# Top-32 attention: masks on VectorE alone, GpSimd's sums after a unit's last mask, row counts added up by TensorE

**Trace summary.** How to read it: one execution, slowest core, us unless ns; L and a number is a source line. 1 busy time by engine, 2 the same in 40 slices (tenths; PEclk the granted TensorE clock), 3 DMA queues, 4 the chain that set the end, 5 groups by cost and what they waited for, 6 DMA issues and landing times. The chain is left out here.

```text
span 3227.4 us, 60397 instructions
## 1 busy us (share of the span) xinstructions
PE 2547.5 (79%) x24642; PEld 1716.6 (53%) x24642; DVE 1600.9 (50%) x3412; ACT 1041.9 (32%) x1271; POOL 1068.3 (33%) x549
## 2 busy tenths in 40 slices
PE   7587777543276587687999999999999589898588
PEld 3245444321242465245777677677665357777356
DVE  4979787925622345113544444454451445454442
ACT  3555555510302021102434333433442123333111
POOL 0768676820000010001666566556566100000000
PEclk8566766566577799789999999999999589999689
DMA  3001121000000100012010000001000200000342
GB/s 106 1 30 50 36 73 38 2 13 18 1 20 26 41 2 2 28 28 47 2 31 11 2 21 21 2 11 31 1 2 1 80 1 3 3 3 3 158 177 111
DMA packets 63445, 99.69 MB, mean 31 GB/s; under 512 B 8199, under 2 KB 48922, under 8 KB 58828
## 3 DMA queue, kind: packets, MB, share of 16 engines
q1 hardware_dynamic: 62988, 95.77, 9.6%
q0 software_dynamic: 192, 0.13, 0.0%
HBM read 94.76 MB, written 1.05 MB: 30 GB/s over the span
## 5 line engine op out<-in xcount | busy, mean ns | idle before, releaser
L1823 POOL TENSOR_TENSOR ctx_total<-ctx_total,ctx_pT 128x1024 f32<-128x1024 f32 x240 | 564.6, 2352 | 350.8 <-ACT ctx_pT L2020 349.0
L1986 DVE TENSOR_REDUCE ctx_tops<-ctx_sc 128x1 f32<-128x512 f32 x512 | 329.4, 686 | 275.7 <-PE ctx_sc L1911 271.4
L2020 ACT ACTIVATE ctx_pT<-ctx_work 128x1024 f32<-128x1024 f32 x256 | 261.9, 1023 | 541.9 <-PE ctx_work L1870 537.4
L1842 PE MATMUL ctx_acc<-ctx_pT,ctx_v 128*64 128x256 f32 x2048 | 277.5, 392 | 1.2 <-DVE ctx_o_all L1974 1.1
L1870 PE MATMUL ctx_work<-ctx_qT,ctx_kT 64*128 64x256 f32 x2048 | 264.3, 378 | 0.0
L513 DVE MAX8 topk_cand<-topk_s 128x8 f32<-128x128 f32 x1024 | 226.5, 280 | 30.4 <-ACT topk_s L697 29.9
L1870 PEld LDWEIGHTS ctx_work<-ctx_qT,ctx_kT 64*128 64x128 f32 x2048 | 196.8, 189 | 34.0
L428 PE MATMUL topk_work<-topk_kT,topk_qT 32*128 32x512 f32 x512 | 210.2, 932 | 0.0
L1898 PEld LDWEIGHTS ctx_proj<-ctx_wv,ctx_ctxR 64*128 64x128 f32 x3072 | 191.1, 189 | 19.6 <-DVE ctx_v L1998 13.1
L1898 PE MATMUL ctx_proj<-ctx_wv,ctx_ctxR 64*128 64x128 f32 x3072 | 195.5, 274 | 7.0 <-DVE ctx_v L1998 4.8
L1884 PE MATMUL ctx_proj<-ctx_ctxR,ctx_wk 64*128 64x256 f32 x1536 | 191.7, 383 | 4.1 <-ACT ctx_kTb L2026 3.2
(11 more groups left out here) (612 smaller groups left out, 4473.4 us busy)
## 6 DMA issues: line engine op xcount, KB each, us to landing
moe_w<-in_moe_w_dram SPq DMA_DIRECT2D x32, 1024.0 KB, 7.6
topk_ctxc<-in_ctxT_dram SPq DMA_DIRECT2D x64, 192.0 KB, 3.0
topk_ctx<-in_ctx_dram SPq DMA_DIRECT2D x4, 3072.0 KB, 13.5
ctx_ctxR<-in_ctxT_dram SPq DMA_DIRECT2D x64, 192.0 KB, 3.8
mlp_w<-in_L_xattn_W_dram SPq DMA_DIRECT2D x2, 1024.0 KB
branches_vw<-in_lat_ws_dram SPq DMA_DIRECT2D x1, 1536.0 KB, 6.7
branches_v<-in_lat_ww_dram SPq DMA_DIRECT2D x1, 1536.0 KB, 14.3
keep_x<-in_x_dram SPq DMA_DIRECT2D x1, 1024.0 KB, 5.3
```

Source lines behind the costliest of these rows:

```text
L1823: ins = nc.gpsimd.tensor_tensor(sums, sums, p, ALU.add)
L1842: ins = nc.tensor.matmul(acc[H2[e], 0:T], v[:, slot, g, e * CD:(e + 1) * CD], pT[:, s % PS, e, j, :], start=(g == 0), stop=(g == KT_N - 1))
L1986: nc.vector.tensor_reduce(tops[:, k, w // TPB:w // TPB + 1], sc[:, (2 * w + e) % 3, :], X, ALU.max).then_inc(max_free, 1)
L2020: nc.scalar.activation(pT[:, s % PS].rearrange("p e j t -> p e (j t)"), work[:], ACT.Exp).then_inc(p_ready, 1)
```

**Old kernel.**

| | us |
|---|---|
| median of 3 runs | 3218.17 (3217.49 to 3220.67) |
| the profiled execution | 3229.21, span 3227.4 |
| TensorE busy | 2547.5 (79%) |
| VectorE busy | 1600.9 (50%) |
| ScalarE busy | 1041.9 (32%) |
| GpSimd busy | 1068.3 (33%) |

**Computes.**

```python
scores = jnp.einsum('bthd,bghd->bhtg', Q, K) / np.sqrt(DH)
scores = jnp.where(vision_mask[:, None, None, :], scores, -jnp.inf)
topv, topi = jax.lax.top_k(scores, K_TOP)          # K_TOP = 32
probs = jax.nn.softmax(topv, axis=-1)
attn = jnp.zeros_like(scores).at[bi, hi, ti, topi].set(probs)
attn_mean = attn.mean(axis=1)                      # over the 4 heads
V = x_vision @ Wv
c_t = jnp.einsum('btg,bgd->btd', attn_mean, V)
```

**Modification.** All 8 masks of a unit go to VectorE. GpSimd starts on a unit only after its last mask, and does join and sum quarter by quarter; the last unit's joins and sums are done by VectorE. The check's row counts are added up over the partitions by four small TensorE matmuls against a column of ones (`count_up`), and VectorE compares the one total instead of reducing, transposing and reducing. On TensorE, `count_up(w)` stands at the end of each unit's program, behind the scores of unit w+1 and, in an even unit, behind `attend`. The `attend` steps and ScalarE's exponentials are spread between the score rounds.

```diff
-        DVE_B = 1
+        A_LINKS, B_LINKS = 2, 3
 # GpSimd
-                for u in range(UNITS):
-                    if u % 2:
-                        for c in range(4):
-                            pool.wait_ge(masked, 4 * u + c + 1)
-                            sa = slot(u, 0)[:, quarter(c)]
+                for u in range(UNITS - 1):
+
+                    pool.wait_ge(masked, 8 * u + 8)
+                    for c in range(4):
+                        sa = slot(u, 0)[:, quarter(c)]
+                        if u % 2:
                             nc.gpsimd.tensor_tensor(sa, sa, slot(u - 1, 0)[:, quarter(c)], ALU.add).then_inc(joined, 1)
-                        pool.wait_ge(joined, 4 * (u // 2) + 4)
-                    pool.wait_ge(sound, u + 1)
-                    if GQ:
-                        keep(u, 0)
-                        for n in range(1, GQ):
-                            keep(u, n)
-                            weigh(u, n - 1)
...
-                        weigh(u, GQ - 1)
-                    for c in range(0 if DVE_B else 2, 4):
-                        add(u, c)
+                            pool.wait_ge(joined, 4 * (u // 2) + c + 1)
+                        nc.gpsimd.tensor_tensor(sa, sa, slot(u, 1)[:, quarter(c)], ALU.add).then_inc(added, 1)
                     pool.wait_ge(added, 4 * u + 4)
 # TensorE
+                def count_up(u):
+                    pe.wait_ge(checked, u * (A_LINKS + B_LINKS) + 2 * A_LINKS)
+                    if u:
+                        pe.wait_ge(checked, u * (A_LINKS + B_LINKS))
+                    for k in range(4):
+                        ins = nc.tensor.matmul(acc[0:1, DV:DV + 1], ones_col[:], reach[:, k:k + 1],
+                                               start=(k == 0), stop=(k == 3))
+                    ins.then_inc(counted, 1)
...
                     else:
-                        scores(w + 1, range(6))
-                        attend(g, [0, 1])
+                        scores(w + 1, range(4))
+                        attend(g, [0, 1, 2])
+                        scores(w + 1, range(4, 6))
+                        attend(g, [3, 4])
                         scores(w + 1, range(6, SC))
-                        attend(g, range(2, TU + 1))
+                        attend(g, range(5, TU + 1))
+                    count_up(w)
 # VectorE: the check's five steps become one
-                    dve.wait_ge(checked, u * (A_LINKS + B_LINKS) + A_LINKS + k)
-                    if k == 2:
-                        ins = v.tensor_reduce(total[:, 0:1], reach[:], X, ALU.add)
-                    elif k == 3:
-                        ins = v.tensor_scalar(fail[:, 0:1], total[:, 0:1], 2 * K_TOP + 0.5, None, ALU.is_ge)
-                    elif k == 4:
-                        ins = v.transpose(failT[:], fail[:])
-                    elif k == 5:
-                        for j in range(4):
-                            ins = v.tensor_reduce(four[0:1, j:j + 1], failT[32 * j:32 * j + 1, :], X, ALU.max)
-                    else:
-                        ins = v.tensor_reduce(failed[:, 0:1], four[0:1, :], X, ALU.max)
-                    ins.then_inc(checked, 1)
+                    dve.wait_ge(counted, u + 1)
+                    v.tensor_scalar(failed[:, 0:1], acc[0:1, DV:DV + 1], P * 2 * K_TOP + 0.5, None, ALU.is_ge
+                                    ).then_inc(checked, 1)
...
+                def last_sums():
+
+                    u = UNITS - 1
+                    for c in range(4):
+                        sa = slot(u, 0)[:, quarter(c)]
+                        dve.wait_ge(masked, 8 * u + 8)
+                        dve.wait_ge(added, 4 * u)
+                        v.tensor_tensor(sa, sa, slot(u - 1, 0)[:, quarter(c)], ALU.add).then_inc(joined, 1)
+                        dve.wait_ge(joined, 4 * (u // 2) + c + 1)
+                        v.tensor_tensor(sa, sa, slot(u, 1)[:, quarter(c)], ALU.add).then_inc(added, 1)
+                    dve.wait_ge(added, 4 * UNITS)
...
-                        mask(u, c)
+                        mask(u, 0, c)
...
-                    for c in range(2 * DVE_B):
-                        mask_b(u, c)
+                    for c in range(4):
+                        mask(u, 1, c)
+                last_sums()
 # ScalarE
                     elif w % FH == FH - 1:
...
                         exponentials(w, 0)
                         for n in range(2, KR):
                             keys(w // FH + 1, n)
-                        fetch(w + 1, range(SC))
+                        fetch(w + 1, range(2))
+                        exponentials(w, 1, [0])
+                        fetch(w + 1, range(2, 6))
+                        exponentials(w, 1, [1])
+                        fetch(w + 1, range(6, SC))
                     elif w % 2:
...
                         exponentials(w, 0)
-                        fetch(w + 1, range(4, SC))
-                    else:
+                        fetch(w + 1, range(4, 6))
+                        exponentials(w, 1, [0])
+                        fetch(w + 1, range(6, SC))
+                        exponentials(w, 1, [1])
...
+                    else:
+                        fetch(w + 1, range(2))
+                        turned(g, range(2))
+                        exponentials(w, 0)
+                        fetch(w + 1, range(2, 4))
+                        turned(g, range(2, 4))
                         fetch(w + 1, range(4, 6))
-                        if g >= 0:
-                            turned(g, range(2))
+                        turned(g, range(4, 6))
+                        exponentials(w, 1, [0])
                         fetch(w + 1, range(6, SC))
-                    exponentials(w, 1)
-                    if w % 2 == 0 and g >= 0:
-                        turned(g, range(2, TU))
+                        turned(g, range(6, TU))
+                        exponentials(w, 1, [1])
```

More of the change, by code:

```diff
@@ L279, in topk_attention_stage @@
         ntop, reach = st.sb("ntop", [P, 2, 2]), st.sb("reach", [P, 4])
-        fail, failT, four = st.sb("fail", [P, 32]), st.sb("failT", [P, 32]), st.sb("four", [P, 4])
+        marks32, ones_col = st.sb("marks32", [P, 32]), st.sb("ones_col", [P, 1])
         failed = st.sb("failed", [1, 2], I32)
@@ L297, in topk_attention_stage @@
         cands, chain, top_ready, checked = st.sem("cands"), st.sem("chain"), st.sem("top_ready"), st.sem("checked")
+        counted = st.sem("counted")
         norm_step, e_ready = st.sem("norm_step"), st.sem("e_ready")
-        masked, sound, b_masked = st.sem("masked"), st.sem("sound"), st.sem("b_masked")
-        b_split, b_kept = st.sem("b_split"), st.sem("b_kept")
+        masked = st.sem("masked")
         joined, added = st.sem("joined"), st.sem("added")
@@ L344, in _ @@
                                    ).then_inc(seen_landed, 16)
[L346 to L357, removed]
@@ L359, in add @@
-                def add(u, c):
-                    pool.wait_ge(masked, 4 * u + c + 1)
-                    if c < 2 * DVE_B:
-                        pool.wait_ge(b_split, 2 * DVE_B * u + c + 1)
-                    else:
-                        pool.wait_ge(b_masked, GQ * u + c - 2 * DVE_B + 1)
-                    sa = slot(u, 0)[:, quarter(c)]
-                    nc.gpsimd.tensor_tensor(sa, sa, slot(u, 1)[:, quarter(c)], ALU.add).then_inc(added, 1)
-                for u in range(UNITS):
-                    if u % 2:
-                        for c in range(4):
-                            pool.wait_ge(masked, 4 * u + c + 1)
-                            sa = slot(u, 0)[:, quarter(c)]
-                            nc.gpsimd.tensor_tensor(sa, sa, slot(u - 1, 0)[:, quarter(c)], ALU.add).then_inc(joined, 1)
-                        pool.wait_ge(joined, 4 * (u // 2) + 4)
-                    pool.wait_ge(sound, u + 1)
-                    if GQ:
-                        keep(u, 0)
-                        for n in range(1, GQ):
-                            keep(u, n)
-                            weigh(u, n - 1)
-                            if not DVE_B and n >= 2:
-                                add(u, n - 2)
-                        weigh(u, GQ - 1)
-                    for c in range(0 if DVE_B else 2, 4):
-                        add(u, c)
@@ L504, in _ @@
                 STEPS = 2 * ROUNDS + 7
-                A_LINKS, B_LINKS = 2, 7
                 def candidates(u, x, parts):
@@ L525, in threshold @@
                     if k == 2 * ROUNDS - 2 and u >= 2:
-                        if x == 0:
-                            dve.wait_ge(masked, 4 * (u - 1))
-                        else:
[L529 to L532, removed]
+                        dve.wait_ge(masked, 8 * (u - 1))
                     dve.sem_inc(passed, 1)
@@ L600, in whole_row, with mask @@
                         step(v.tensor_scalar(ei, ei, total[:, 0:1], 1.0 / FH, ALU.mult, ALU.mult))
[L602 to L614, removed]
+                def mask(u, x, c):
```

(48 more changed lines are left out.)

**After the run.** The edit cost 2.2% of the run time.

The changed kernel took 3295.39 us (median of 4 runs, 3275.85 to 3300.56) against 3219.42 us (3217.49 to 3230.29) for the kernel before on the same chip: a ratio of 1.0218, 95% interval 1.018 to 1.0255. It is slower. The medians lie 76.0 us apart; the two profiled executions, which the rest of the text compares, have spans of 3227.4 and 3291.3 us, 63.9 us apart.

What follows compares the result with a forecast made beforehand. VectorE's order of work was taken to set the stage's pace. Seven groups at +19 - 8 us (+77 us) and an end about 16 us earlier sum to +61 us: 3280 us, slower, between 3215 and 3360 us.

Steps and rivals of the forecast that it cites:

- The wait in even units: VectorE's masks wait for TensorE's count, 36 to 46 us after the last mask: even units 51 instead of 32.1 us, +19.
- Odd units: Eight undisturbed VectorE masks, 9.8 us, and earlier exponentials make an odd unit 8 us shorter on the mean.
- What the change takes away: In odd units: GpSimd's joins slowing VectorE's masks (four 9.05 us against 4.88 alone) and second-tile exponentials 10 us late.
- The end of the stage: Two-fold sums on VectorE let the turning start about 16 us earlier than 658.9 us.
- The way to the other side: Attend ends by VectorE's check, about 25 us after the masks: even units +2.5 us, about 3164 us; chance of faster 0.17.
- The sum: Whole kernel: seven groups at +19 - 8 us, +77 us, with the stage's end 16 us earlier, give +61 us, 3280 us.

**Why the prediction was right.**

The forecast was 3280 us and slower; 3295 us was measured. The main cause of the loss is where the count stands: TensorE works through its program in order, the four small matmuls of the count stood behind the next unit's scores and all of `attend`, and VectorE may not mask before it has them. VectorE waited 159.3 us for the count over the stage. With the check back on VectorE and everything else as changed, the kernel took 3189.9 us, 1.1% under the kernel before; with the count still on TensorE but moved up to about where VectorE asks for it, 3186.9 us.

- **The wait in even units, put at +19 us each.** Right: seven even units went from 30.5 to 47.9 us, +17.4 us each. The path was as forecast: in the even unit after 392.7 us GpSimd's joins and sums ended 19.2 us after the last mask (put at 18.6) and the first tile's exponentials 15.6 us after it (put at 15.4). The estimate that the count comes 36 to 46 us after the last mask, some 41, was a few us too long: VectorE's comparison came 34.7 to 39.3 us after it, 36.9 on the mean. TensorE ran this path at both of its clock levels (1.2 and 2.4 GHz): in the even unit after 392.7 us four of attend's matmuls took 2.90 us at first and 1.47 us later, after a stretch with hardly a gap in TensorE's work, and in a later even unit (469.4 to 517.8 us) the mean granted clock was 0.81, against 0.50, the lower level throughout, in the odd unit before it. How much of the estimate's error that is was not measured.
- **Odd units, put at -8 us on the mean.** The mean was -6.3 us, but one step of it failed: the prediction saw the added wait in even units alone. The three odd units at whose end TensorE makes the next batch's keys wait too, 14.2, 14.4 and 14.4 us, because there the count stands behind the projections, the new keys and all eight score rounds. Those units gained 5.6 us each; without the wait they would have gained more, which the kernel with the count moved up bears out: there one of them took 35.3 us (from 299.8 to 335.1 us) in place of 45.9. With the check back on VectorE the seven odd units were 10.0 us shorter than before on the mean.
- **What the change takes away, joins beside the masks and late exponentials.** Right on the joins: all 128 masks took 1275 to 1285 ns, where before single ones took up to 3382 ns beside GpSimd's joins. On the exponentials right only in part: no mask waited for them, but the wait for the count hid some of it, as with the check back on VectorE the masks waited 37.9 us for exponentials, against 60.2 us before the change. VectorE's candidate search, which reads one tensor from SBUF, took 269 to 296 ns beside GpSimd's sums as without them.
- **The end of the stage, put at -16 us.** Mis-sized: from the last mask to the last reading of attend's sum it went from 28.7 to 19.9 us, -8.8 us. Only 12.5 us had lain between the last mask and TensorE's turning of the sums, and they fell to 2.6 us; so the forecast's 16 us can only have taken in the shorter masks of the last unit, which were already counted with the odd units.
- **The way to the other side** was that TensorE and ScalarE finish attend by the time VectorE reaches its check. They did not: VectorE waited 13.0 to 19.6 us in each of the seven even units. The forecast for that case, 3164 us with even units 2.5 us longer, lay 54 us under the kernel before. The two kernels nearest to it, with the check back on VectorE and with the count moved up, took 39.8 and 42.8 us less than the kernel before; with the check back on VectorE even units were 6.0 us longer, as masks also waited for exponentials there.
- **The sum.** +121.5 in even units, -43.9 in odd ones, -5.5 in the first two and -8.8 at the end make +63.3 us in the trace, against +61 us forecast from +133, -56, nothing and -16. The odd units and the end gave some 19 us less than forecast, the even and the first two units came out some 17 us better, and these misses cancelled by luck: the sum is better than its terms. By the medians the change cost 76.0 us.

GpSimd's later and longer sums were the strongest other reading of the profile, since GpSimd now starts only at a unit's last mask. With its joins cut to one column the kernel still took 3283.5 us, 1.8% over the kernel before, and VectorE still waited 146.9 us for the count. So these sums are not the main cause; what they are worth by themselves is not shown, as four even units became 22.3 us shorter in all and two others 9.9 us longer, with TensorE's granted clock moving with them.

The Trainium skill, page "SBUF — State Buffer", section "Who interferes with whom", says that a VectorE instruction with two SBUF inputs contends with a GpSimd instruction that reads SBUF, and that one with a single such input, outside the two-port modes, does not. The traces agree: the masks have two SBUF inputs and took up to 3382 ns beside the joins, 1275 to 1285 ns in the changed kernel, where GpSimd starts only after them; the candidate search has one and kept its time.

**What to carry to other kernels.**

Moving a tiny reduction to another engine moves it into that engine's program order: what it costs is not its 0.34 us but everything that stands ahead of it when the answer is wanted. So place it where the asking engine arrives, and read the place off the waiting engine's row of waits. When a change that also removes real costs comes out slower, put back the one new dependency alone: here that turned 2.2% slower into 1.1% faster.

**What the runs showed of the hardware that was not expected.**

Little: the hand-over itself was cheap. Where the count was not held up, VectorE's comparison waited 0.23 us for it (odd units at 285.7 and 458.5 us). At 458.5 us only 0.43 us passed between the end of VectorE's last step on the row counts and its comparison of the total, the four matmuls and their 0.34 us among them.
